# One transformer layer on eight cores: the order of signs and ternary additions in FFN1

### What is the reference?

```python
def quantize(w):                       # ternary weights
    gamma = mean(abs(w))
    return clip(round(w / (gamma + 1e-8)), -1.0, 1.0)

# x [8, 2048, 2048], one entry per core; H=16 query heads, 4 key/value heads of 128
h = layernorm(x)
q, k, v = h @ Wq.T, h @ Wk.T, h @ Wv.T          # q and k also get the rotary embedding
q, k = elu(q) + 1, elu(k) + 1
o[s] = (q[s] @ cumsum(k v)[s]) / (q[s] . cumsum(k)[s] + 1e-6)   # causal linear attention
x = x + layernorm(o @ Wo.T)
h = layernorm(x)                                # x1 below
hidden = sigmoid(h @ quantize(w1).T) * (h @ quantize(w2).T)     # w1, w2: [5632, 2048]
x = x + layernorm(hidden @ quantize(w3).T)      # w3: [2048, 5632]
```

### What was edited?

Three things. In `signs0` the second sign of a strip goes to one of two halves of `sgn2` by turns, so that it waits for the addition before the last one and not for the last; the additions of strips 2 and 3 of the first pair, `tern0(2)` and `tern0(3)`, move from tile 14 to tile 15, behind `x1_tile(14)`. From unit 4 on, the second `sign_b` of a q = 0 unit is ahead of that unit's two gates and no longer behind them. In unit 3, `tern(5)` and `sums(2)` come right behind `c12` and no longer behind `hid2`. No arithmetic is added or removed.

```diff
--- before.py
+++ after.py
@@ -1071,8 +1071,8 @@
                     act.wait_ge(t_o, 64)
                 w = n // 2
                 act.activation(aw(0, n), land0[n % 2], AF.Sign, bias=thr[:, 2 * w:2 * w + 1])
-                after(act, p0_q, n)
-                act.activation(sgn2[:, 0:1024], land0[n % 2], AF.Sign,
+                after(act, p0_q, n - 1)
+                act.activation(sgn2[:, 1024 * (n % 2):1024 * (n % 2) + 1024], land0[n % 2], AF.Sign,
                                bias=thr[:, 2 * w + 1:2 * w + 2]).then_inc(p0_sgn, 1)
 
             def sign_a(k):
@@ -1185,10 +1185,10 @@
                     sign_a(nxt + 1)
                 if hc in W3_AT and q == 1:
                     below3(2 * W3_AT[hc] + 1)
+                if u >= 4 and hc + 1 < NHC and q == 0:
+                    sign_b(nxt + 1)
                 gate2(u)
                 gate1(u)
-                if u >= 4 and hc + 1 < NHC and q == 0:
-                    sign_b(nxt + 1)
                 if u >= 3 and hc + 2 < NHC and q == 1:
                     sign_a(nxt + 2 if u > 3 else 6)
 
@@ -1415,7 +1415,7 @@
 
             def tern0(n):
                 dve.wait_ge(p0_sgn, n + 1)
-                dve.tensor_tensor(aw(0, n), aw(0, n), sgn2[:, 0:1024], OP.add).then_inc(p0_q, 1)
+                dve.tensor_tensor(aw(0, n), aw(0, n), sgn2[:, 1024 * (n % 2):1024 * (n % 2) + 1024], OP.add).then_inc(p0_q, 1)
 
             def tern(k):
                 dve.wait_ge(c_sgn, k - 1)
@@ -1454,6 +1454,9 @@
                     dve.reduce_sum(gsum[:, 1:2], gcol[:, 88:176], axis=AXL.X).then_inc(g_sum, 1)
                 neg_mean(i - 1)
                 x1_tile(i - 1)
+                if i == 15:
+                    tern0(2)
+                    tern0(3)
                 stat_o(i, 0)
                 stat_o(i, 1)
                 norm2(i - 1)
@@ -1469,9 +1472,9 @@
                     ins.then_inc(g_thr, 1)
                 if 10 <= i <= 13:
                     diffs0(i - 2)
-                if i in (13, 14):
-                    tern0(2 * (i - 13))
-                    tern0(2 * (i - 13) + 1)
+                if i == 13:
+                    tern0(0)
+                    tern0(1)
             sums(0, (0,))
             stat_o(15, 3)
             aggr_o(15)
@@ -1584,14 +1587,14 @@
                 if hc in W3_AT and q == 1:
                     tern3(2 * W3_AT[hc])
                 c12(u)
+                if u == 3:
+                    tern(5)
+                    sums(2)
                 c11(u)
                 c22(u)
                 hid2(u)
                 for k in (g3[1:2] if q == 0 else []):
                     gam3(k)
-                if u == 3:
-                    tern(5)
-                    sums(2)
                 if hc in W3_AT and q == 1:
                     tern3(2 * W3_AT[hc] + 1)
                 if hc == max(W3_AT) + 1 and q == 0:
```

### What does the profiler show before the change?

The page is one execution under the profiler, slowest core; times in us unless marked ns, Lnnn a source line. Parts: engine busy times, 40 slices in busy tenths (PEclk is TensorE's granted clock), DMA queues, the critical chain, the costliest instruction groups (busy, mean ns, idle before and its releaser), DMA issues.

```text
span 2382.2 us, 33928 instructions; the slowest of 8 cores (2373.3 to 2382.2 us)
## 1 busy us (share of the span) xinstructions
PE 2296.7 (96%) x11044; PEld 1048.0 (44%) x11044; DVE 1582.4 (66%) x2043; ACT 1223.5 (51%) x1569; POOL 123.2 (5%) x166
## 2 busy tenths in 40 slices
PE   5999999989998999999999999999999999999997
PEld 2444444434444444444444444444444444444443
DVE  5678987867677677777658888888884333235544
ACT  4647777766656555555556766666663000011222
POOL 1000000000000000000001110110110000000000
PEclk8999999999999999999999999999999999999999
DMA  8899899878864466676546666666665533366764
GB/s 260 261 267 260 254 261 264 257 237 268 286 208 148 174 239 241 235 251 225 191 150 223 217 235 214 235 235 212 234 206 198 184 133 133 121 218 236 265 238 168
DMA packets 95546, 526.53 MB, mean 221 GB/s; under 512 B 10576, under 2 KB 10704, under 8 KB 59536
## 3 DMA queue, kind: packets, MB, share of 16 engines
q1 hardware_dynamic: 71728, 405.60, 52.0%
q0 software_dynamic: 23648, 118.76, 14.5%
HBM read 439.12 MB, written 85.20 MB: 220 GB/s over the span
## 4 chain that ended last, share of the span: by engine, by line
PE 72%; DVE 8%; issue 7%; ACT 6%; DMA 5%; DVEq 0%; ACTq 0%; POOLq 0%; SPq 0%
PE psa L795 24%; PE psa L902 16%; PE psb L795 9%; PE psa L649 8%; PE psb L902 6%; PE psa L734 4%; DMA arena<-w2s 3%; PE psb L734 2%; DVE arena L1251 2%; DMA arena<-x 1%; ACT arena L1094 1%; PE psa L631 1%; DVE arena L1423 1%; DVE arena L1356 1%; DMA arena<-wv 1%
## 5 line engine op out<-in xcount | busy, mean ns | idle before, releaser
L795 PE MATMUL psa<-arena 128*128 128x512 f16 x3520 | 791.4, 380 | 21.7 <-ACT arena L1112 11.7
L795 PEld LDWEIGHTS psa<-arena 128*128 128x128 f16 x3520 | 341.3, 98 | 449.4 <-issue 50.9
L902 PE MATMUL psa<-arena 128*128 128x512 fp8e4 x1760 | 385.2, 379 | 0.7 <-ACT arena L1219 0.7
L795 PE MATMUL psb<-arena 128*128 128x512 f16 x1408 | 325.7, 379 | 0.0
L649 PE MATMUL psa<-arena 128*128 128x512 bf16 x1280 | 309.4, 379 | 2.1 <-DVE arena L1298 2.1
L902 PEld LDWEIGHTS psa<-arena 128*128 128x128 f16 x1760 | 172.2, 98 | 208.6 <-issue 1.3
L795 PEld LDWEIGHTS psb<-arena 128*128 128x128 f16 x1408 | 137.7, 98 | 165.7 <-issue 0.2
L649 PEld LDWEIGHTS psa<-arena 128*128 128x128 bf16 x1280 | 122.1, 98 | 140.4 <-issue 6.0
L1086 ACT ACTIVATE arena<-arena 128x2048 f16<-128x2048 f32 x86 | 171.8, 1998 | 1.0 <-DMA arena<-w1s 1.0
L1094 ACT ACTIVATE arena<-arena 128x2048 f16<-128x2048 f32 x86 | 171.7, 1996 | 0.0
L1125 ACT ACTIVATE arena<-arena 128x512 f32<-128x512 f32 x88 | 55.0, 625 | 213.6 <-DVE arena L1488 213.1
(11 more groups left out here) (145 smaller groups left out, 2512.3 us busy)
## 6 DMA issues: line engine op xcount, KB each, us to landing
arena<-w3s SPq DMA_DIRECT2D x88, 1024.0 KB, 6.0
arena<-w1s SPq DMA_DIRECT2D x90, 512.0 KB, 7.5
arena<-w2s SPq DMA_DIRECT2D x90, 512.0 KB, 6.2
arena<-w1s SPq DMA_DIRECT2D x43, 1024.0 KB, 6.7
arena<-w2s SPq DMA_DIRECT2D x43, 1024.0 KB, 6.4
arena<-hids SPq DMA_DIRECT2D x13, 2816.0 KB, 12.0
arena<-x POOLq DMA_DIRECT2D x32, 1024.0 KB, 8.8
hids<-arena POOLq DMA_DIRECT2D x44, 512.0 KB, 7.6
```

Source lines behind the costliest of these rows:

```text
L795: mm = pe.matmul(bank(dst), w[:, 128 * d:128 * d + 128], x(d), start=(first and d == 0), stop=(d == 7), skip_group_check=True)
L902: mm = pe.matmul(bank(dst), w, cb[sl][:, k], start=(first and k == 0), stop=(k == KP - 1), skip_group_check=True)
```

### How long did it take before?

| what | value |
|---|---|
| timed, median | 2387.95 us |
| the profiled execution's own time | 2383.75 us |
| its span, slowest core (all cores 2373.3 to 2382.2) | 2382.2 us |
| TensorE matmul busy | 2296.7 us, 96% |
| VectorE busy | 1582.4 us, 66% |
| ScalarE busy | 1223.5 us, 51% |
| chain that ended last | PE 72%, DVE 8%, issue 7%, ACT 6%, DMA 5% |

### What happened to the run time?

Change in run time: +0.31%.

The changed kernel takes 2396.28 us (median), the kernel before 2388.10 us in the same comparison: the ratio is 1.0031, with a 95% interval of 1.0018 to 1.0045. The change costs 7 to 8 us. The forecast was 5 us less, with a range up to 2387 us.

A forecast was written before the change was run, and what follows sets the result against it. The prediction took TensorE to bound the kernel wherever its operands are ready. Gains of 3 + 2.2 + 0, about 5 us, took 2387.95 to 2383 us; it predicted 2382.5 us, 2373 to 2387 us in 8 of 10 cases.

The forecast's parts named there:

- The start of FFN1: Before the first pair's P5, TensorE's 4.43 us wait becomes two short ones; gain 1.5 to 3.3 us, summed as 3.
- the upper end of the forecast: At the start of FFN1, 3.3 us: the eight matmuls run at usual pace, 1.89 us, taking another 1.7 us off.
- the earlier start of P5: First pair of FFN1: tile 14 shifts 2.8 us ahead, less about 1.25 us for two additions; P5 starts 1.5 us earlier.
- The sums of pair 2: After unit 3's gates: TensorE's 2.54 us wait goes, 0.3 us returns at P6 waiting on its copy; gain 2.2 us.
- The long stretch: TensorE's 24 waits for the copy of P1, 11.7 us in all, should only move between units; gain near 0.
- second tight chain: Same pair: FFN2 weights' additions, sums, ternary on VectorE, awaited 4.01 us by ScalarE, then gates, sign, copy, TensorE; keeps the gap.
- the gap only moves: In the pair, the removed 0.49 us wait of the q = 1 unit should reappear in the q = 0 unit; gain near 0.
- way to no gain: First pair: P1's new wait holds it up and the other gaps absorb the rest, giving 2388.5 us.
- The other way out: Long stretch: if the second tight chain has slack, the 11.7 us of waits come off as well, giving 2372 us.

### Why was the prediction wrong?

**The main cause.** The kernel became 0.31% slower because the second sign of a q = 0 unit (`sign_b` on ScalarE; each pair of w1 and w2 strips is used by two units, q = 0 and q = 1), put ahead of the sigmoids (`gate2`, `gate1`), frees the landing place of its strip earlier. The 1 MB load of the next w1 strip, which used to be issued 3.4 us after the store of the converted w3, is now issued 2.3 us ahead of it, a move of 5.7 us. On core 3 the stores land in 8.2 us instead of 4.4; `tern3` (the ternary step for w3 on VectorE), which overwrites what the store reads and needs that place 8.2 us after the first store's issue, waits 20.7 us in all, and the stretch that converts w3 takes 556.5 us instead of 534.4. With the sign left in its new place and only this load held until 4.4 us behind the store, the stores land in 4.2 to 4.5 us, the stretch takes 534.3 to 534.5 us on every core, and the kernel takes 2379.10 us against 2385.95 us before (ratio 0.9973). With that sign alone moved in the kernel before, it took 2402.87 us against 2387.30 us (ratio 1.0059). By these ratios the sign costs about 14 us alone and, as the difference of 1.0031 and 0.9962 (with the sign put back), about 16 us in the whole change; the other two parts win back part of it.

This fits a page of the Trainium skill: "DMA: Bandwidth & Descriptors", section "Issuing engines are not separate DMA queues", says that transfers started by different engines end up on the same 16 DMA engines and interleave. Here the load is issued by SyncE and the stores by GpSimd, and on core 3 the stores take nearly twice as long beside it (8.2 us instead of 4.4); that the DMA engines are what they contend for, no run shows.

**The start of FFN1, said to gain 1.5 to 3.3 us: right in its mechanism, sized low.** It gained 4.1 us. The first P1 does wait for the two additions now (1.55 us, put at 1.1), the long gap of 4.43 us became two of 1.5 us, and the eight matmuls of the first P5 went from 3.57 to 1.89 us, as the upper end of the forecast assumed. The term that was sized low is the earlier start of P5: put at 1.5 us, it was 2.2 us (on core 0, 51.5 us behind the small matmul of the thresholds before and 49.3 us now), as VectorE's statistics of tile 14 moved ahead by about 3.4 us (from 44.93 to 41.56 us behind the same matmul) and not by the estimated 2.8 us. With the 1.7 us of the eight matmuls this makes 3.9 of the 4.1 us.

**The sums of pair 2, said to gain 2.2 us: right.** The wait of 2.54 us is gone, 0.24 us came back at P6, which waits for a copy, so 2.3 us.

Together these two give 6.4 us on core 0, and 6.3 to 7.7 us by core. With the sign put back behind the gates they stand alone: 2379.91 us against 2387.30 us, a ratio of 0.9962.

**The long stretch, said to gain nearly nothing: the step that failed.** Its term in the sum was "near 0"; on core 3 of the profiled execution it was a loss of 22.1 us. What the forecast said of the engines alone held. It was that TensorE's wait in the q = 1 unit would only move to the q = 0 unit, since additions, sums and ternary on VectorE with the gates and a sign on ScalarE form a second tight chain. Core 6 of the changed kernel, where no store was waited for, shows just this: no wait in the one, 0.68 us in the other, a stretch of 534.3 us against 534.4. The version with the load held longer shows it on all eight cores. But "the gap only moves" treated the sign as work on ScalarE alone. The sign is also what releases a landing place, and SyncE issues a load at that moment. Neither the forecast's "near 0" nor its way to no gain (the first pair held up, 2388.5 us) had a transfer in it, though the chain it named as tight has one entry that waits for a store. The trace of before held the numbers: the second store is issued 1.0 us behind the first and lands 4.4 us later, and the place is needed 8.2 us after the first, so 2.8 us were to spare, and only as long as nothing joined the stores.

**The other way out, 2372 us if the second chain has slack,** did not occur in any run: with no collision the stretch stays at 534.4 us, with the sign on either side of the gates. (By its own terms it would have been 2383 - 11.7 = 2371.3 us.) The sign's new place is worth nothing here even at its best; the two versions without the collision, with the sign put back and with the load held longer, took 0.9962 and 0.9973 of the kernel before, with overlapping intervals.

**What stays open.** Why the cores differ. In the profiled execution of the change, cores 6 and 7 lost nothing and cores 2 and 3 lost 22 to 27 us, with one program on all and the load 2.3 us ahead of the store on cores 3, 5, 6 and 7 alike; in that of the sign alone it was 6 and 7 that lost most. The losers change from one execution to the next, and they come in pairs (0 and 1, 2 and 3, 4 and 5, 6 and 7): in 17 of 20 executions of the two kernels with the load ahead of the store (the whole change, and the sign alone) the two slowest cores were such a pair, but in only 1 of 12 of the two versions without the collision. So traffic of the neighbouring core may play a part; no run tried it. Nor was it tried which resource the load and the stores contend for.

### What carries over to other kernels?

When an instruction that ends a buffer's use is moved earlier, ask which transfer it sets off and what is in flight at that moment; a free place is a load issued, and on all paths that are tight the transfers count as links. Measure the slack of every transfer in a tight chain (here: needed 8.2 us after issue, landing in 4.4) before moving another one next to it, and if the computation wants the early order, hold the load by a wait of its own. If a wait of TensorE ends in a loop over several engines, find the chain with the period of the loop; taking one wait away that lies beside it moves the gap and no more.

### What did the runs show that was not expected?

- How steep the effect is: with the same load issued 3.4 us behind the first store, the stores landed in 4.4 us on core 3; 2.5 us behind, in 6.3 us. The two are not the same kernel in all else, but the version with the load 4.4 us behind it has the early sign too and lands in 4.5 us.
- How uneven it is: the same program, the same execution, and a stretch of 534.3 us on one core and 561.5 us on another.
- Two idle gaps of 1.5 us, with eight matmuls between them, left TensorE at a granted clock of 1.00; one of 4.43 us was followed by eight matmuls at 3.57 us, twice the time.
